# Decoder layer with attention, a selective scan and a small feed-forward: the last step rebuilt by query tiles, the scan one tile ahead, and two moves in the POOL queue

**Profiler page.** How to read it: one execution, slowest core, us unless ns; L and a number is a source line. 1 busy time by engine, 2 the same in 40 slices (tenths; PEclk the granted TensorE clock), 3 DMA queues, 4 the chain that set the end, 5 groups by cost and what they waited for, 6 DMA issues and landing times.

```text
span 303.3 us, 5403 instructions
## 1 busy us (share of the span) xinstructions
PE 280.7 (93%) x1864; PEld 239.3 (79%) x1864; DVE 257.9 (85%) x323; ACT 224.5 (74%) x643; POOL 152.8 (50%) x184
## 2 busy tenths in 40 slices
PE   3995899999998998999999999999999999899593
PEld 2653678789896987899888988898988989678373
DVE  0496799969999999995989999987749999998766
ACT  2449989687886799697678887888857897954634
POOL 2481639880926984926174936483624519112100
PEclk9999999999999999999999999999999999999978
DMA  7999300378375718284866566766770647354312
GB/s 233 345 351 275 150 9 2 89 224 198 82 209 96 200 36 207 55 207 80 212 132 171 140 138 145 168 140 134 165 189 0 170 93 192 71 103 78 61 37 69
DMA packets 18954, 42.89 MB, mean 141 GB/s; under 512 B 3304, under 2 KB 9968, under 8 KB 18928
## 3 DMA queue, kind: packets, MB, share of 16 engines
q0 software_dynamic: 5264, 15.73, 28.5%
q1 hardware_dynamic: 13664, 26.82, 27.6%
HBM read 25.64 MB, written 1.18 MB: 88 GB/s over the span
## 4 chain that ended last, share of the span: by engine, by line
PE 50%; DVE 7%; ACT 5%; issue 2%; POOL 0%; POOLq 0%; DVEq 0%; ACTq 0%
PE proj_ps L475 12%; PE o_ps L461 6%; PE s_ps L434 5%; PE pt_ps L449 4%; PE w_ps L357 3%; PE w_ps L358 3%; PE w_ps L359 3%; PE o_ps L462 3%; PE s_ps L424 2%; PE t_ps L551 2%; DVE wqkv_f L1012 2%; PE t_ps L524 1%; PE t_ps L543 1%; ACT e_sb L717 1%; PE t_ps L535 1%
## 5 line engine op out<-in xcount | busy, mean ns | idle before, releaser
L1347 POOL TENSOR_SCALAR e_sb<-e_sb,rsum 128x128 f32<-128x128 f32 x120 | 101.7, 1000 | 18.9 <-DVE rsum L984 18.9
L1012 DVE TENSOR_TENSOR_SCAN wqkv_f<-decay,wqkv_f 128x1024 f32<-128x1024 f32 x32 | 76.0, 2376 | 1.4 <-ACT decay L747 0.2
L1336 POOL DMA_DIRECT2D y_sb<-wqkv_f x27 | 23.2, 859 | 79.5 <-DMA y_sb<-wqkv_f 38.0
L475 PE MATMUL proj_ps<-wp_f,o_sb 128*128 128x256 f32 x256 | 60.8, 380 | 0.4 <-ACT o_sb L732 0.4
L747 ACT ACTIVATE decay<-dt,a_mat 128x255 f32<-128x255 f32 x128 | 54.1, 499 | 0.7 <-DVE dt L1177 0.7
L475 PEld LDWEIGHTS proj_ps<-wp_f,o_sb 128*128 128x128 f32 x256 | 46.2, 190 | 6.7 <-ACT o_sb L732 0.8
L980 DVE TENSOR_REDUCE negmax<-s_ps 128x2 f32<-128x512 f32 (+1 forms) x48 | 31.5, 683 | 15.8 <-PE s_ps L424 15.1
L357 PE MATMUL w_ps<-xT_hi,wqkv_hi 128*128 128x256 f16 x150 | 41.0, 273 | 1.9 <-ACT q_sb L695 1.9
L1004 DVE TENSOR_TENSOR wqkv_f<-du,b_row 128x1024 f32<-128x1024 f32 x32 | 41.0, 1280 | 0.0
L358 PE MATMUL w_ps<-xT_lo,wqkv_hi 128*128 128x256 f16 x150 | 40.9, 273 | 0.0
L359 PE MATMUL w_ps<-xT_hi,wqkv_lo 128*128 128x256 f16 x150 | 40.9, 273 | 0.0
(11 more groups left out here) (194 smaller groups left out, 518.5 us busy)
## 6 DMA issues: line engine op xcount, KB each, us to landing
y_sb<-wqkv_f POOLq DMA_DIRECT2D x27, 512.0 KB, 5.4
b_row<-bc_rows SPq DMA_DIRECT2D x16, 512.0 KB, 4.8
c_row<-bc_rows SPq DMA_DIRECT2D x16, 512.0 KB, 4.4
wp_f<-in_wpT SPq DMA_DIRECT2D x1, 2048.0 KB, 13.1
wqkv_f<-in_wqkvT SPq DMA_DIRECT2D x1, 1536.0 KB, 7.8
resid<-in_x SPq DMA_DIRECT2D x1, 1024.0 KB, 5.3
y_sb<-u POOLq DMA_DIRECT2D x4, 256.0 KB, 3.9
wqkv_f<-in_wqkvT SPq DMA_DIRECT2D x1, 768.0 KB, 7.5
```

What stands on the lines that cost most here:

```text
L475: m = pe.matmul(proj_ps[:, a * HID:(a + 1) * HID], o_sb[:, h, a * P:(a + 1) * P], wp_f[:, g * QPG + h, :], start=g == h == a == 0, stop=g ...
L1012: dve.tensor_tensor_scan(h_st[:, t % RING, :], decay[:, t % RING, :], drive[:, t % 2, :], 0.0, ALU.mult, ALU.add).then_inc(scan_done, 1)
L1347: pool.tensor_scalar(e, e, rsum[:, i % 2, 2 * h + n:2 * h + n + 1], 1.0, ALU.mult, ALU.mult).then_inc(e_scaled, 1)
```

**Timings so far.**

- time, median of 3 runs: 307.46 us (305.01 to 307.73)
- profiled execution: 305.24 us, its span 303.3 us
- PE busy: 280.7 us (93%)
- DVE busy: 257.9 us (85%)
- ACT busy: 224.5 us (74%)
- POOL busy: 152.8 us (50%)
- adding DMAs of a scan tile: 27, 512 KB each, 5.4 us from issue to landing (median)
- granted TensorE clock, 260 to 285 us: 1.00
- granted clock, 285 to 290, 290 to 295, 295 to 303 us: 0.81, 0.85, 0.92

**Computes.**

```python
x = layernorm(x + attn(x, weight_qkv, weight_proj))
x = layernorm(x + mamba(ctx_1024, z=x, ...))
x = layernorm(x + ffn(x, W_up, W_down, W_gate, W_expert))

def mamba(...):
    ...                                   # u = silu(conv(...)), dt = softplus(...), B_t, C_t from u
    state = state * exp(d * A) + (d * u) * b     # 16 states, 256 channels, 256 time steps
    y = sum over the states of state * c
    y = y + D * u
    return (y * silu(z)).T                # z: the first result, its token axis taken as channel axis
def ffn(x, ...):
    rw = softmax(top_k(x @ W_gate.T, 2))
    return relu(x @ W_up.T) @ W_down.T + sum(rw) * (x @ W_expert)
```

**Modification.**

- Scan tiles by step: steps 12 to 16 take tiles 22 23 24, 25 26, 27 28, 29 30 and 31, where steps 12 to 16 took 22 23, 24 25, 26 27, 28 29 and 30 31.
- The loop runs 16 steps. What was step 16 is written out for PE, ACT and DVE. There the transposes, value products and projections of group 15 go by query tile (the first 128 queries of all four heads, then the other 128), each tile with PSUM banks and SBUF buffers of its own, and each with its own projection, add, moments and scale.
- In that end the first norm is not written out as a whole: DVE subtracts the mean, SiLU takes the scale, and the second residual multiplies by it. The gate goes in two halves.
- x2 transposes, logits and top two of batch 2 are in other places, `up`, `down` and `expert` of batch 2 stand at other places in the end, `expert` with another bank. `last_norm` of batch 2's predecessor stands ahead of the end's SiLU on ACT.
- The adding DMA of `u` times D for batch 3 comes ahead of its third tile instead of its sixth.
- In steps 13 and 14 POOL scales the exponentials before it issues the step's first adding DMA.
- The idle products on PE are 4 and 2 instead of 2, 2 and 2.

```diff
+LAST_TILES = ([22, 23, 24], [25, 26], [27, 28], [29, 30], [31])
 def scan_tiles(s):
-    return FIRST_TILES[s] if s < len(FIRST_TILES) else [2 * s - 2, 2 * s - 1]
+    if s < len(FIRST_TILES):
+        return FIRST_TILES[s]
+    return LAST_TILES[s - STEPS] if s >= STEPS - len(LAST_TILES) else [2 * s - 2, 2 * s - 1]
-WARM = (2, 2, 2)
+WARM = (4, 2)
-BEHIND = ((LB - 1, "up"), (LB - 1, "down"), (LB - 1, "shared"), (LB - 1, "relu"), (LB - 2, "out"))
+BEHIND = ((LB - 1, "x2T"), (LB - 1, "logits"), (LB - 1, "top"))
-SKIP_AT = 4
+SKIP_AT = (4, 4, 4, 1)
...
 # PE, behind the loop
-            up(LB - 1, (0,))
-            project(LAST - 1, 1)
...
+            pe.wait_ge(w_free, w_unit(i, 2) + 1)
+            last_transposes(0)
+            gate_logits(LB - 1)
+            project(i - 1, 1)
             pe.wait_ge(exp_done, QPG * NG)
+            last_transposes(1)
+            last_transposes(2)
+            last_values(0)
+            up(LB - 1, (0,))
+            last_project(0)
+            pe.wait_ge(o_done, 2 * i)
+            last_values(1)
+            last_values(2)
             up(LB - 1, (1,))
-            idle_products(WARM[0])
+            last_project(1)
             down(LB - 1)
-            pe.wait_ge(gated_ready, B)
-            pe.wait_ge(w_free, w_unit(NG - 1, 2) + 1)
-            for a in range(2):
-                for j in range(2):
+            expert_out(LB - 1)
+            pe.wait_ge(proj_added, B)
+            for j in range(2):
+                pe.wait_ge(last_gated, j + 1)
+                for a in range(2):
                     m = pe.transpose(last_ps["gT"][a][:, j * P:(j + 1) * P],
                                      gated[:, j * HID + a * P:j * HID + (a + 1) * P], ident[:])
-                m.then_inc(last_full[f"gT{a}"], 1)
-            expert_out(LB - 1)
-            idle_products(WARM[1])
+                    if j:
+                        m.then_inc(last_full[f"gT{a}"], 1)
+            idle_products(WARM[0])
...
 # ACT, behind the loop
+            last_pt_copy(0)
+            last_pt_copy(1)
+            last_pt_copy(2)
+            last_copy_out(0)
+            route_exps(LB - 1)
+            last_norm(LB - 2)
             act.preload_act_table(ACT.Silu)
+            last_copy_out(1)
             relu(LB - 1)
-            act.wait_ge(last_shift, 1)
             for a in range(2):
                 t = 2 * LB + a
-                act.activation(z_silu[:, a * HID:(a + 1) * HID], resid[:, t, :], ACT.Silu, bias=shift[:, 0, t:t + 1],
+                act.wait_ge(last_centred, a + 1)
+                act.wait_ge(last_pow, a + 1)
+                act.activation(z_silu[:, a * HID:(a + 1) * HID], resid[:, t, :], ACT.Silu,
                                scale=rstd[:, 0, t:t + 1]).then_inc(z_ready, 1)
-            for t in (2 * LB, 2 * LB + 1):
-                act.activation(resid[:, t, :], resid[:, t, :], ACT.Identity, bias=shift[:, 0, t:t + 1],
-                               scale=rstd[:, 0, t:t + 1]).then_inc(x1_ready, 1)
             act.preload_act_table_set("natural_log_exp_and_others")
-            last_norm(LB - 2)
...
 # DVE, behind the loop
-            sum_last_tile()
-            add_projection(LB)
-            dve.wait_ge(last_shift, 1)
-            fold_last()
-            gate(LB)
-            routing_weights(LB - 1)
-            mix_shared(LB - 1)
...
+            def add_last(a):
+                t = 2 * LB + a
+                dve.wait_ge(proj_added, B)
+                dve.wait_ge(last_proj, a + 1)
+                dve.tensor_tensor(resid[:, t, :], last_proj_ps[a], resid[:, t, :], ALU.add).then_inc(last_added, 1)
+                dve.wait_ge(last_added, a + 1)
+                moments_of(resid[:, t, :], 0, a)
+                dve.wait_ge(mv_done[0], t + 1)
+                dve.tensor_scalar(resid[:, t, :], resid[:, t, :], mv[:, 0, t, 0:1], None, ALU.subtract).then_inc(last_centred, 1)
...
+            drive_in(TILES - 1)
+            top_two(LB - 1)
+            scan(TILES - 1)
+            times_c(TILES - 1)
+            add_groups()
+            sum_last_tile()
+            add_last(0)
+            fold_last()
+            routing_weights(LB - 1)
+            add_last(1)
+            gate_last(0)
+            mix_shared(LB - 1)
+            gate_last(1)
             for a in range(2):
+                t = 2 * LB + a
                 dve.wait_ge(last_full[f"gT{a}"], 1)
-                dve.tensor_tensor(res2[:, a, :], last_ps["gT"][a][:, 0:HID], resid[:, 2 * LB + a, :],
-                                  ALU.add).then_inc(last_res2, 1)
+                dve.scalar_tensor_tensor(out=res2[:, a, :], in0=resid[:, t, :], scalar=rstd[:, 0, t:t + 1],
+                                         in1=last_ps["gT"][a][:, 0:HID], op0=ALU.mult, op1=ALU.add).then_inc(last_res2, 1)
...
 # POOL
-            for s in range(STEPS):
-                if s == 5:
+            for s in range(NG):
+                if s in (5, 13, 14):
                     scale_rows(s)
+                if s == 13:
+                    fold_halves(2)
                 for t in scan_tiles(s)[:1]:
                     accumulate(t)
-                if 0 < s < NG - 1 and s != 5:
+                if 0 < s < NG - 1 and s not in (5, 13, 14):
                     scale_rows(s)
...
                 for t in scan_tiles(s)[1:]:
-                    accumulate(t)
-            norm_scale(0, LB)
+                    if t < TILES - 2:
+                        accumulate(t)
+            accumulate(TILES - 2)
+            for a in range(2):
+                last_factor(a)
```

More of the change, by code:

```diff
@@ L69 @@
             "out": (7, "0")}
-WARM = (2, 2, 2)
+WARM = (4, 2)
 UNITS = ("gT", "x2T", "logits", "up", "down", "expert")
-BY_POOL = ((0, LB),)
-BEHIND = ((LB - 1, "up"), (LB - 1, "down"), (LB - 1, "shared"), (LB - 1, "relu"), (LB - 2, "out"))
+BEHIND = ((LB - 1, "x2T"), (LB - 1, "logits"), (LB - 1, "top"))
 NORMS = ("norm1", "res2", "expert")
@@ L99, in sums_upto @@
     b, m = divmod(t, TPB)
-    return sums_of(b - 1) + m + (1 if m > SKIP_AT else 0)
+    return sums_of(b - 1) + m + (1 if m > SKIP_AT[b] else 0)
 def t_unit(b, unit):
@@ L211, in decoder_kernel, with expert_ps @@
         in_ps = [pt_ps, t_ps, o_ps, proj_ps]
-        last_ps = {"gT": (w_ps, s_ps[:, 1, :]), "x2T": (pt_ps, proj_ps), "up": (s_ps[:, 0, :], s_ps[:, 1, :]),
-                   "logits": o_ps, "down": (t_ps, w_ps), "expert": (s_ps[:, 2, :], pt_ps)}
+        last_pt = [q_sb[:, 0:512], e_sb[:, 0, :, :].rearrange("p h t -> p (h t)")[:, 0:512],
+                   e_sb[:, 0, :, :].rearrange("p h t -> p (h t)")[:, 512:1024]]
+        last_osb = [q_sb[:, 512:1024], e_sb[:, 0, :, :].rearrange("p h t -> p (h t)")[:, 1024:1536]]
+        last_pt_ps, last_o_ps = (w_ps, s_ps[:, 0, :], s_ps[:, 1, :]), (s_ps[:, 2, :], o_ps)
+        last_proj_ps = (pt_ps[:, 0:HID], w_ps[:, 0:HID])
+        last_ps = {"gT": (s_ps[:, 0, :], proj_ps), "x2T": (s_ps[:, 1, :], o_ps), "up": (s_ps[:, 2, :], w_ps),
+                   "logits": s_ps[:, 0, :], "down": (s_ps[:, 1, :], o_ps), "expert": (pt_ps, t_ps)}
+        def expert_ps(b):
+            return last_ps["up"][0] if b == LB - 1 else t_ps
         first_ps = [w_ps, s_ps[:, 2, :], s_ps[:, 1, :]]
@@ L264, in decoder_kernel @@
         last_rstd = [sem(f"last_rstd{n}") for n in range(3)]
-        last_shift, last_step = sem("last_shift"), sem("last_step")
+        last_pt_ready, last_pt_out, last_pv = sem("last_pt_ready"), sem("last_pt_out"), sem("last_pv")
+        last_o_done, last_proj, last_added = sem("last_o_done"), sem("last_proj"), sem("last_added")
+        last_centred, last_veps, last_pow = sem("last_centred"), sem("last_veps"), sem("last_pow")
+        last_gated = sem("last_gated")
         sig_step, z_done = sem("sig_step"), sem("z_done")
@@ L341, in _ @@
                 load_rows(k)
-                if k == 12:
+                if k == 13:
                     store(0)
@@ L439, in transposes @@
                 k = QPG * i + h
[L440 to L443, removed]
+                pe.wait_ge(e_scaled, 2 * k + 2)
                 if k:
@@ L547, in expert_out @@
             def expert_out(b):
-                pe.wait_ge(t_free, t_unit(b, "expert"))
+                if b < LB - 1:
+                    pe.wait_ge(t_free, t_unit(b, "expert"))
+                o = expert_ps(b)
                 for a in range(2):
                     for k in range(KT):
-                        m = pe.matmul(t_ps[:, a * HID:(a + 1) * HID], x2T[:, k, a * P:(a + 1) * P], exp_w[:, k, :],
+                        m = pe.matmul(o[:, a * HID:(a + 1) * HID], x2T[:, k, a * P:(a + 1) * P], exp_w[:, k, :],
                                       start=k == 0, stop=k == KT - 1)
@@ L615, in _ @@
                     transposes(j, 3)
+                if s == NG - 1:
+                    x2_transposes(LB - 1)
                 phases(tail_at(PE_TAIL, s, "b"))
@@ L623, in _, with last_transposes @@
                     pv(j, 3)
-            up(LB - 1, (0,))
-            project(LAST - 1, 1)
```

(116 more changed lines are left out.)

2 lines of the change are left out of this document (removed).

**Predicted.** It took the last steps as bound by PE and DVE together, the end as one chain; gains of 1 to 2, 3 and 0.5 to 1 us, taken as 4.5 off 305.24 us, plus 1.5 for the median: 302.2 us, range 298.5 to 305.3.

**After the run.** Faster: a run takes 0.52% less time than it did.

| | before | changed |
|---|---|---|
| median | 307.44 us (305.01 to 309.02, 20 runs) | 305.44 us (303.51 to 308.37, 20 runs) |
| ratio, 95% interval | | 0.9948 (0.9926 to 0.9970) |
| profiled execution, its span | 305.24 us, 303.3 us | 306.21 us, 304.4 us |

What follows compares the result with a forecast made beforehand.

Steps and rivals of the forecast that it cites:

- The scan tile ahead lets DVE be done before the last projection: Kernel's end: the scan tile taken ahead fills DVE idle time, such as 3.45 us, so DVE finishes before the last projection.
- PE ends its last projection 1 to 2 us earlier: Rebuilt end: PE no longer waits for copies between heads, so its last projection ends 1 to 2 us earlier.
- The last adding DMA is issued at 275 to 277 us and lands at 280 to 282 us: Serial chain of adding DMAs, 5.4 us each: last issue moves from 278.88 to 275 to 277 us, landing 280 to 282.
- The folds may hold the add and leave a gain of 2.5 to 3.5 us: On DVE the fold stands ahead of the second tile's add and may hold it, leaving 2.5 to 3.5 us gain.
- a tile's path: Behind the last projection only the second query tile remains, about 4 us if both folds are done, saving 3 us more.
- that of no hold: Kernel's end with both folds done by then, so the second tile's add is not held: 5 to 6 us gain altogether.
- its three terms: Gains at the end: last projection 1 to 2 us, second tile's shorter path 3 us, `expert_out` moved 0.5 to 1 us.
- `expert_out` moved into the wait frees PE, 0.5 to 1 us: Behind the last projection: `expert_out`, 3.26 us, moves into PE's wait, freeing PE for x2 transposes; 0.5 to 1 us gain.
- The rival of 309 us: Step 14's scales wait on POOL behind three step-13 DMAs, PE and DMAs some 5 us later; slower by over 1%: 0.06.

Runs made afterwards that it cites:

- run 24: Not a label but part of "run 24 times": the kernel before, unchanged, timed in 24 runs on one chip beside the four experiment kernels, 306.85 us.

**Why the prediction was wrong.**

The forecast was 302.2 us, 298.5 to 305.3 us; the median is 305.44 us, 3.2 us more. The direction was right, the gain more than twice too large: 4.5 us, where the medians lie 2.0 us apart and the ratio gives 1.6 us. The other 0.7 us of the miss are the starting point: the forecast took 306.7 us for the kernel before, by adding 1.5 us to its profiled execution, and its median is 307.44 us.

**Main cause of the measured outcome.** The rebuilt end brought the second residual only 1.2 us forward (31.8 us behind the first score product of step 15, the point from which the traces are compared, and 33.0 us before), because a chain of adding DMAs held it; with that chain started earlier it came 4.1 us forward (28.8 us). These DMAs add scan tiles into one accumulator, each waits for the one before it, and from step 13 on they run without a gap for 41.8 us, from 240.54 us to 282.38 us. On DVE the two folds that need the last of them stand ahead of the second query tile's add; the projection lay ready at 281.44 us, the add started at 284.45 us. With the folds moved behind that add, the kernel took 303.82 us (ratio 0.990 to the kernel before); with the fold of batch 2 issued ahead of the eight scales of step 13, which starts the chain 7.2 us earlier, it took 301.70 us (ratio 0.984, four runs). The changed kernel has a ratio of 0.995. With all of the change but the rebuilt end the kernel took 306.33 us (ratio 0.997, interval 0.993 to 1.000), so the times don't show that the rebuilt end, held as it was, brought anything. In the traces of the two variants with a moved fold the chain that ended last runs over PE's last projection and no longer over the adding DMAs.

**"The scan tile ahead lets DVE be done before the last projection": right, and worth nothing by itself.** With all of the change but the rebuilt end, DVE waited 4.76 us instead of 0.70 us for the last projection, and the add that follows began where it had, 26.0 against 25.9 us behind the scores of step 15.

**"PE ends its last projection 1 to 2 us earlier": right, at the low bound.** It ended at 280.44 us before and at 281.44 us after. The profiled execution of the changed kernel was 1.98 us late already ahead of the change; with these taken off, PE was done 1.0 us earlier. It did not count, because the add waited for the folds.

**"The last adding DMA is issued at 275 to 277 us and lands at 280 to 282 us": right.** Less the same 1.98 us it was issued at 275.85 us and DVE went on at 280.4 us.

**"The folds may hold the add and leave a gain of 2.5 to 3.5 us": this step failed.** The hold came, but what stands behind the landing was not added up. The folds and four routing operations take 2.1 us (282.38 to 284.45 us), and then the whole path of the second tile, from add to second residual, takes another 3.9 us (to 288.31 us). From the landing that is 5.9 us, and 280.4 plus 5.9 is 286.3 us, against the 287.54 us at which the second residual had started before: 1.2 us, and not 3. The trace of before has these lengths: 0.70 and 0.69 us for the folds and about 0.7 us for the routing operations, and the prediction itself put a tile's path at about 4 us. The 4.5 us that were taken then lay between this case and that of no hold (its three terms add up to 4.5 to 6 us, where it says 5 to 6), although the landing at 280 to 282 us, behind a projection done by about 279 us, had already decided for the hold.

**"`expert_out` moved into the wait frees PE, 0.5 to 1 us": failed, with the other sign.** The x2 transposes did start sooner behind the second residual, 2.6 instead of 3.9 us. But PE's granted clock was at 0.50 until 294 us, and the idle products and the first tile's up products took longer than at 1.00 (1.91 against 1.03 us, 1.64 against 1.13 us); from the second residual to the end it was 16.1 us against 15.8 us. The figures at 1.00 are from the kernel with nine more idle products in the waits, where this stretch took 15.1 us in the profile, while its ratio (0.994) did not differ from that of the changed kernel beyond the interval. With the DMAs started earlier, PE had no wait left around `expert_out`: it went from it straight to the gate's transposes.

**The rival of 309 us, in which step 14's scales wait on POOL behind three DMAs and PE and the DMA chain run late with them**, did not come about: the scales did start later, at 256.90 instead of 250.16 us (4.8 us once the 1.98 us are taken off), but the eight took 4.5 us instead of 6.4, and step 15 began 14.97 us behind step 14, against 14.96 us before.

**What to carry to other kernels.**

When work is moved ahead, look at the serial chain that takes it up. Add its links from its first issue to its landing, and behind the landing add everything that stands on the same engine before the work that is to gain. Here an instruction that waited for a DMA belonged behind the work of its engine that didn't need it, and the head of the serial chain ahead of work in the issuing queue that had to wait anyway. By the difference of the ratios these two small moves were worth 0.5% and 1.1%, as much as the change and twice as much; only the second is clear of the noise in the times, and the two together were not run. Line two traces up at a point ahead of the change before comparing their ends; here 1.98 us of difference lay there, more than the effect.

**What the runs showed of the hardware.**

**POOL's scales took longer beside the scan tile put into DVE's idle time.** The eight scales of step 12 took 5.47 us before and 9.49 us after (8.5 to 9.2 us in the four other kernels with the tile ahead); the scan tile taken ahead runs beside them. POOL's scales in both traces, first before, then after:

```profile
engine op xcount: duration ns min/median/max, first and last start us, forms
L1347 POOL TENSOR_SCALAR e_sb<-e_sb,rsum x8: 369/476/1622, 215.6 to 220.6; 128x128 f32<-128x128 f32 x4, 128x256 f32<-128x256 f32 x4
```

```profile
L1442 POOL TENSOR_SCALAR e_sb<-e_sb,rsum x8: 365/960/2494, 217.5 to 226.6; 128x128 f32<-128x128 f32 x4, 128x256 f32<-128x256 f32 x4
```

DVE's timeline of the changed kernel beside them:

```profile
219.01 1.23 DVE L1091 TENSOR_TENSOR wqkv_f<-wqkv_f,c_row 128x1024 f32<-128x1024 f32 x1
220.16 1.22 DVE L1074 TENSOR_TENSOR wqkv_f<-du,b_row 128x1024 f32<-128x1024 f32 x1
...
221.55 2.29 DVE L1082 TENSOR_TENSOR_SCAN wqkv_f<-decay,wqkv_f 128x1024 f32<-128x1024 f32 x1 [0.17 <-ACT decay L802]
```

The longest scale, 2,494 ns from 219.14 us, ran beside the two multiplies (219.01 to 221.38 us), and the next, 2.40 us from 221.62 us, beside the scan (to 223.84 us); the shortest took 0.37 us. That fits scales that wait for whole DVE instructions; no run isolates it. The Trainium skill, SBUF — State Buffer, in "Who interferes with whom", says that a VectorE instruction with two inputs in SBUF contends with a GpSimd instruction that reads SBUF. The trace agrees for the two multiplies, which have both inputs in SBUF, as far as the 2,494 ns beside them go. It cost nothing here, since POOL waited 5.68 us afterwards for step 13's sums.

**One adding DMA beside row loads took 6.6 us.** Of the 512 KB adds of scan tiles in the chain of the changed kernel's end, three (from 261.38, 272.74 and 277.83 us) took 4.5 to 4.6 us each, and the one from 245.01 us took 6.6 us (7.2 us in the kernel with nine more idle products). Two 512 KB row loads were issued at 244.91 and 249.56 us, around it. The coincidence is seen in the trace; the cause is only argued, and it can't be the only one, as the add from 266.47 us took 5.7 us with no row load beside it.

**The clock is not given by the gaps alone.** In the kernel with all of the change but the rebuilt end, PE had the same waits as before ahead of `gated`'s transposes (idle for 2.25 and 2.26 us) and kept a granted clock of 1.00 from 285 us to the end, while the kernel before fell to 0.81 in 285 to 290 us and its `expert_out` took 3.26 us instead of 1.99. From the second residual to the end it took 14.9 us, the kernel before 15.8 us: 0.9 us of one profiled execution that no part of the change explains. The kernel before, run 24 times on one chip, had a mean granted clock between 0.976 and 0.994, so the clock differs between executions of one program. The Trainium skill, TensorE: Matmul & The Clock Gate, Part 1, says of the start of a kernel that the number of slow matmuls differs from run to run of the same kernel; these 24 executions agree that the share of slow time differs, over the whole span.
